# Decoder layer on one core: eight buffers of sums in the last stage instead of four, four of them in attention's row buffers

## The chip, the cores and the metric

The kernel runs on one core of one Trainium2 chip. The metric is device time in microseconds of one execution. Three runs of the kernel before took 1240.48, 1241.49 and 1242.83 us; the median is 1241.49. One more execution was taken with a profile: it took 1238.99 us, and the span in its trace, from the first instruction to the last, is 1236.9 us. All times inside a run below count from the start of that span.

## The reference

One layer of a decoder with its layer norms behind the additions, on x of 32 batches x 256 rows x 256 columns, in float32:

```python
x = _layernorm(x + _L0_attn_ref(x, w_qkv, b_qkv, w_proj, b_proj))          # self attention, 8 heads of 32
x = _layernorm(x + _L0_xattn_ref(x, ctx_1024, mask, Wq, Wkv, Wo))          # 120 rows of context, 4 heads of 64
x = _layernorm(x + _L0_ffn_ref(x, router_w, w1, w2))                       # 8 experts, the best 2 for each row
```

The last line is the one that matters here. For each row the router picks two of eight experts; each expert is relu(row @ w1[e]) @ w2[e]; the two results, each times its weight, are added to the row, and the sum is normalized over its 256 columns: (y - mean) / sqrt(var + eps).

## The kernel before

The program is written out engine by engine, with semaphores between the engines; what stands in an engine's block runs in that order. It has three parts.

Attention, cross attention and the router run over 16 pairs of batches. At the end of a pair, GpSimd sends each row to the lists of the two experts that were chosen, in HBM. `a_rows` (3 units of 128 x 1024 float32: the rows with their residuals and the rows behind the first norm) and `x2` (2 units of 128 x 1032: the rows behind the second norm, as they are sent) are tiles of this part and are not used behind it.

The experts run over tiles of 256 rows of the lists, 71 in all. Each result is already weighted and has half of the row in it, so that the two results of a row add up to what is to be normalized. GpSimd writes them to `expert_results` in HBM, in the order of the tokens, the first choices of all rows ahead of the second choices. The tile `pads` (128 x 4128) holds rows that fill up the lists and is not used behind them.

The last stage, with which the change is concerned, runs over 16 groups of two batches (`C_GROUPS`), and four engines and two DMA queues work on a group:

- SP (`load_sums`, L611 to L614) loads the two results of each row: one DMA of 512 KB for each batch of the group, two for the group, into one of four places (`cy_of`, in the dead tiles of the experts' weights, named sb_w in the rows). The loads of the first four groups are issued at once. Those of group n+4 are issued when the sums of group n have been made: the first batch's on VectorE's sum, the second's on GpSimd's (`csum_ready`, L619 to L623).
- VectorE (`c_stats`, L1556 to L1573) adds the two results of the first batch into the group's buffer of sums, takes the statistics of the 2 x 2 x 256 columns (bn_stats, bn_aggr) and adds eps. The second batch's sum it awaits from GpSimd. `c_shift` (L1575) makes minus mean times inverse root. The order is `c_stats(n)`, then `c_shift(n - 1)`.
- GpSimd (`c_sum`, L1646) adds the two results of the second batch, and makes the inverse root of the variances by a power (L1660), a sum ahead: sum of group n+1, then power of group n.
- ScalarE (L1133 to L1142) normalizes in place with four activations, and issues the store of group n-1 (512 KB, `store_group`) behind the activations of group n.

The buffers of sums are four (`CQ = 4`), all in the dead tile `pads`, and group n uses number n % 4. The sums of group n therefore wait until the store of group n-4 has landed, on VectorE and on GpSimd (`cout_stored`, L1559 and L1649). The small tiles `cstats`, `cmv`, `cve`, `crstd` and `cshift` have four places each as well. SP ends by waiting for all stores.

Of the kernel before, what the change touches and what calls it, by code (L numbers as in the profile page):

```python
# [28 lines left out]
ALU = mybir.AluOpType  # L29
ACT = mybir.ActivationFunctionType  # L30
AX = mybir.AxisListType

P = 128
B, S, D = 32, 256, 256
# [6 lines left out]
T = S // P  # L41
NB = 2
PAIRS = B // NB
TT = NB * T
# [9 lines left out]
CB = 2  # L54
C_GROUPS = B // CB
CQ = 4
SLOTS = TOPK * B * S // ROWS + E
USED = SLOTS - 1
EARLY = 18
# [165 lines left out]
def build(nc, x, ctx_in, mask, w_qkv, b_qkv, w_proj, b_proj, w_q, w_kv, w_o, router_w, w1, w2, consts, out):  # L225
    x_pairs = x.rearrange("(q b) (p t) c -> q p b (t c)", b=NB, t=T)
    out_groups = out.rearrange("(n b) (p t) c -> n p b (t c)", b=CB, t=T)
# [7 lines left out]
    with ExitStack() as stack:  # L235
        def sb(name, shape, dt=F32):
            return stack.enter_context(nc.sbuf_tensor("sb_" + name, shape, dt))

        def sem(name):
            return stack.enter_context(nc.semaphore(name))  # L240
# [20 lines left out]
            for a, b in zip(split_at[:-1], split_at[1:])]  # L261
# [99 lines left out]

        cy_of = [w[:, :, :, :].rearrange("p e x f -> p (e x f)")
                 .rearrange("p (q j k f) -> p q j k f", q=CQ // 2, j=CB, k=TOPK) for w in (w1_sb, w2_sb)]
        csum = pads[:, :, :, :].rearrange("p e t c -> p (e t c)")[:, 0:CQ * CB * T * D]\
            .rearrange("p (q i c) -> p q i c", q=CQ, i=CB * T)
        cstats = sb("cstats", [P, CQ, CB * T, 6])
        cmv = sb("cmv", [P, CQ, CB * T, 2])
        cve = sb("cve", [P, CQ, CB * T])
        crstd = sb("crstd", [P, CQ, CB * T])
        cshift = sb("cshift", [P, CQ, CB * T])  # L370
        chalf = sb("chalf", [P, CB * T])

        psum = [stack.enter_context(nc.psum_tensor(f"bank{i}", [P, 512], F32)) for i in range(BANKS)]
# [65 lines left out]
        crstd_ready = sem("crstd_ready")  # L439
        cshift_ready = sem("cshift_ready")  # L440
        cout_ready = sem("cout_ready")
        cout_stored = [sem(f"cout_stored{i}") for i in range(CQ)]

# [68 lines left out]
        def _(sp):  # L514
# [104 lines left out]
            for n in range(C_GROUPS):  # L619
                if n + CQ < C_GROUPS:  # L620
                    for j in range(CB):
                        sp.wait_ge(csum_ready[j], n + 1)
                        load_sums(n + CQ, j)  # L623
            for q in range(CQ):
                sp.wait_ge(cout_stored[q], 16 * (C_GROUPS // CQ))

        @block.tensor
        def _(pe):
# [352 lines left out]
        def _(act):  # L981
# [145 lines left out]

            def store_group(n):
                act.wait_ge(cout_ready, n + 1)
                act.dma_start(out_groups[n], csum[:, n % CQ, :, :].rearrange("p (b t) c -> p b (t c)", b=CB))\  # L1130
                   .then_inc(cout_stored[n % CQ], 16)

            for n in range(C_GROUPS):  # L1133
                q = n % CQ
                act.wait_ge(cshift_ready, n + 1)
                for i in range(CB * T):
                    last = nc.scalar.activation(csum[:, q, i, :], csum[:, q, i, :], ACT.Identity,  # L1137
                                                bias=cshift[:, q, i:i + 1], scale=crstd[:, q, i:i + 1])
                last.then_inc(cout_ready, 1)
                if n >= 1:  # L1140
                    store_group(n - 1)
# [3 lines left out]
        def _(dve):  # L1145
# [408 lines left out]


            def c_stats(n):  # L1556
                q = n % CQ
                if n >= CQ:
                    dve.wait_ge(cout_stored[q], 16 * (n // CQ))  # L1559
                dve.wait_ge(cy_loaded[q * CB], 16 * (n // CQ) + 16)  # L1560
                nc.vector.tensor_tensor(csum[:, q, 0:T, :].rearrange("p t c -> p (t c)"),
                                        cy_of[q // 2][:, q % 2, 0, 0, :], cy_of[q // 2][:, q % 2, 0, 1, :],
                                        ALU.add).then_inc(csum_ready[0], 1)
                for j in range(CB):
                    dve.wait_ge(csum_ready[j], n + 1)
                    for t in range(T):
                        i = j * T + t
                        nc.vector.bn_stats(cstats[:, q, i, :], csum[:, q, i, :]).then_inc(cstats_ready, 1)
                for i in range(CB * T):
                    dve.wait_ge(cstats_ready, n * (CB * T) + i + 1)  # L1570
                    nc.vector.bn_aggr(cmv[:, q, i, :], cstats[:, q, i, :]).then_inc(cmv_ready, 1)
                dve.wait_ge(cmv_ready, (n + 1) * (CB * T))
                nc.vector.tensor_scalar(cve[:, q, :], cmv[:, q, :, 1], 4.0 * EPS, None, ALU.add).then_inc(cve_ready, 1)  # L1573

            def c_shift(n):  # L1575
                q = n % CQ
                dve.wait_ge(crstd_ready, n + 1)
                nc.vector.scalar_tensor_tensor(cshift[:, q, :], cmv[:, q, :, 0], -1.0, crstd[:, q, :], ALU.mult,  # L1578
                                               ALU.mult).then_inc(cshift_ready, 1)
# [7 lines left out]
        @block.gpsimd  # L1587
        def _(pool):
            pool.wait_ge(setup_done, 1)
            due = pool.alloc_register("pool_due")  # L1590


            def mask_penalty(p, _):
                pool.reg_mov(due, 16 * p + 16)
                pool.wait_ge(setup_done, 1)
                pool.wait_ge(mask_loaded, due)
                nc.gpsimd.tensor_scalar(penalty[:, :, :].rearrange("p i m -> p (i m)"), mask_sb[:, :], -1.0, BIG,
                                        ALU.add, ALU.mult).then_inc(penalty_ready, 1)


            def x_bias(p, _):
                pool.wait_ge(x_loaded, 16 * p + 16)
                if not isinstance(p, int) or p:
                    pool.wait_ge(ln1_var, p * NB)
                nc.gpsimd.tensor_tensor(xb[:, :, :], x_tm[:, :, :], bproj[:, :].unsqueeze(1).broadcast_to([P, TT, D]),  # L1605
                                        ALU.add).then_inc(xb_ready, 1)

            def inverse_root(var, ready, k):
                def stage(p, b):
                    pool.wait_ge(var, p * NB + b + 1)  # L1610
                    nc.gpsimd.tensor_tensor(rstd[:, k, b * T:(b + 1) * T], var_eps[:, k, b * T:(b + 1) * T],  # L1611
                                            minus_half[:, :], ALU.pow).then_inc(ready, 1)
                return stage


            def copy_rows(p, _):
                pool.reg_mov(due, (p + 1) * TT)
                pool.wait_ge(setup_done, 1)
                pool.wait_ge(x2_ready, due)
                nc.gpsimd.tensor_copy(x2[:, 1, :, 0:D], x2[:, 0, :, 0:D]).then_inc(x2_copied, 1)  # L1620

            def send_rows(p, i):
                if i == 0:
                    pool.reg_mov(due, p + 1)
                    pool.wait_ge(setup_done, 1)
                    pool.wait_ge(x2_copied, due)
                    pool.wait_ge(place_ready, due)
                for k in range(TOPK):
                    pool.indirect_dma_start(lists, bass.IndirectOffsetOnAxis(ap=place[:, i, k:k + 1], axis=0),  # L1629
                                            x2[:, k, i, :], None).then_inc(rows_sent, 16)  # L1630

            def b_send(g, s):
                pool.reg_mov(due, HALF * g + s // 2 + 2)
                pool.wait_ge(setup_done, 1)
                pool.wait_ge(bempty[4 + s % 2], due)
                for t in range(T):
                    pool.indirect_dma_start(results, bass.IndirectOffsetOnAxis(ap=bdest[:, s, t:t + 1], axis=0),  # L1637
                                            by[:, s % SENDS, t, :], None).then_inc(by_sent[s % SENDS], 16)

            passes(pool, POOL_ORDER, POOL_TAIL, {"mask": mask_penalty, "xb": x_bias, "rs1": inverse_root(ln1_var, ln1_rstd, 0),  # L1640
                                      "rs2": inverse_root(ln2_var, ln2_rstd, 1), "copy": copy_rows, "send": send_rows},
                   {"bsend": at_slot(b_send)})
            b_passes(pool, [None, None, b_send])


            def c_sum(n):  # L1646
                q = n % CQ
                if n >= CQ:
                    pool.wait_ge(cout_stored[q], 16 * (n // CQ))  # L1649
                pool.wait_ge(cy_loaded[q * CB + 1], 16 * (n // CQ) + 16)  # L1650
                nc.gpsimd.tensor_tensor(csum[:, q, T:2 * T, :].rearrange("p t c -> p (t c)"),  # L1651
                                        cy_of[q // 2][:, q % 2, 1, 0, :], cy_of[q // 2][:, q % 2, 1, 1, :],
                                        ALU.add).then_inc(csum_ready[1], 1)

            c_sum(0)
            for n in range(C_GROUPS):
                if n + 1 < C_GROUPS:
                    c_sum(n + 1)
                pool.wait_ge(cve_ready, n + 1)
                nc.gpsimd.tensor_tensor(crstd[:, n % CQ, :], cve[:, n % CQ, :], chalf[:, :], ALU.pow).then_inc(crstd_ready, 1)  # L1660


_INS = ["x", "ctx_1024", "mask_BxSxS2_bf1", "L0_attn_w_qkv", "L0_attn_b_qkv", "L0_attn_w_proj", "L0_attn_b_proj",
# [41 lines left out]
```

## Time and profile before

| | us |
|---|---|
| median of three runs | 1241.49 (1240.48 to 1242.83) |
| profiled execution, whole | 1238.99 |
| its span | 1236.9 |
| last expert result computed by VectorE | 1153.7 |
| first load of the last stage issued by SP | 1159.0 |
| last store issued by ScalarE | 1233.6 |

The profile gives, for the span, busy times of each engine: TensorE 84%, VectorE 74%, ScalarE 67%, GpSimd 34%. These are means over three parts of different kinds. The last stage is the last 77.9 us, 6.3% of the span, and TensorE has no work in it. In a row of a timeline stand the start and the duration, the engine, the line, the operation, the tiles (out<-in), and in brackets how long the engine stood idle before and what ended that. "ACTq" and "SPq" are the queues of instructions that issue DMAs; how long the transfer takes is not in such a row.

### The profile page before, as it was taken

The page shows a single profiled execution, that of the slowest core. Times are in us where ns is not written, and L with a number is a line of the kernel's source. Part 1 is how long each engine was busy: PE and PEld are TensorE (multiplying, and loading weights), DVE is VectorE, ACT ScalarE, POOL GpSimd, SP SyncE. Part 2 cuts the span into 40 slices and gives each one's busy share as a digit, 9 for nine tenths or more (in the row PEclk, how much of TensorE's full clock was granted, in tenths as well). Part 3 has the DMA queues.
Part 4 walks back from the last instruction along what each step waited for, and adds up shares of the span by engine and source line. Part 5 has one row for each costly group of instructions (what it writes and reads, how often), then busy time and mean ns, then how long its engine had stood idle before and what let it go on. Part 6 is the DMA issues. An engine that isn't in the chain of part 4 may idle for free.

```text
span 1236.9 us, 33761 instructions
## 1 busy us (share of the span) xinstructions
PE 1035.4 (84%) x10984; PEld 853.6 (69%) x10985; DVE 913.2 (74%) x2604; ACT 832.5 (67%) x2543; POOL 418.8 (34%) x418
## 2 busy tenths in 40 slices
PE   3357999999999999999999999998796999999200
PEld 2335676777777767777677777775586999999200
DVE  3526587787786867868778778686878888888555
ACT  1545778878888788788887888876553555555145
POOL 0001022330431413414233043141256655555555
PEclk9568999999999999999999999998998999999655
DMA  3040000110101101101011010101336555554696
GB/s 106 1 154 27 2 28 27 44 55 11 53 34 35 53 13 48 59 11 53 26 41 54 11 53 34 44 28 64 96 99 206 156 159 164 156 163 149 225 386 247
DMA packets 59911, 104.33 MB, mean 84 GB/s; under 512 B 14224, under 2 KB 23184, under 8 KB 59856
## 3 DMA queue, kind: packets, MB, share of 16 engines
q1 hardware_dynamic: 39392, 59.37, 15.7%
q0 software_dynamic: 12960, 35.54, 7.9%
q10 hardware_dynamic: 7504, 8.73, 2.0%
q8 instruction: 30, 0.49, 0.2%
q14 instruction: 25, 0.20, 0.1%
HBM read 55.47 MB, written 48.14 MB: 84 GB/s over the span
## 4 chain that ended last, share of the span: by engine, by line
PE 67%; DVE 13%; ACT 6%; issue 6%; DMA 4%; POOL 3%; DVEq 0%; SPq 0%; ACTq 0%; POOLq 0%
PE bank L635 40%; PE bank L695 4%; ACT bank L1026 3%; PE bank L725 3%; PE bank L844 3%; DVE sb_nmax L1241 3%; PE bank L758 2%; PE bank L943 2%; PE bank L874 2%; PE bank L720 2%; POOL sb_pads L1651 2%; PE bank L864 1%; PE bank L889 1%; DMA sb_self_rows<-in_x 1%; PE bank L645 1%
## 5 line engine op out<-in xcount | busy, mean ns | idle before, releaser
L635 PE MATMUL bank<-sb_split_area 128*128 128x256 f32 (+1 forms) x1728 | 302.2, 328 | 14.3 <-DVE sb_split_area L1208 12.3
L635 PEld LDWEIGHTS bank<-sb_split_area 128*128 128x128 f32 x1728 | 253.8, 193 | 52.5 <-issue 19.4
L1026 ACT ACTIVATE bank<-bank,sb_nmax 128x256 f32<-128x256 f32 x512 | 231.4, 460 | 67.2 <-DVE sb_nmax L1241 67.2
L1629 POOL DMA_INDIRECT expert_rows<-sb_x,sb_place x128 | 126.4, 987 | 258.3 <-DVE sb_place L1436 222.1
L1637 POOL DMA_INDIRECT expert_results<-sb_w,sb_bdest x142 | 137.4, 967 | 92.2 <-DVE sb_w L1535 66.1
L1241 DVE TENSOR_REDUCE sb_nmax<-bank 128x2 f32<-128x512 f32 x256 | 158.8, 684 | 8.7 <-PE bank L695 7.9
L1611 POOL TENSOR_TENSOR sb_rstd<-sb_var_eps,sb_minus_half 128x2 f32<-128x2 f32 x64 | 47.9, 751 | 332.0 <-DVE sb_var_eps L1296 332.0
L1044 ACT ACTIVATE sb_w<-bank 128x512 f32<-128x512 f32 x256 | 133.4, 627 | 31.7 <-PE bank L725 31.7
L635 PE MATMUL bank<-sb_qk_area 128*128 128x256 f32 x852 | 120.2, 291 | 8.4 <-DVE sb_qk_area L1521 8.4
L635 PE MATMUL bank<-sb_split_area,sb_bhT 128*128 x852 | 115.9, 286 | 2.3 <-DVE sb_bhT L1526 2.2
L635 PEld LDWEIGHTS bank<-sb_qk_area 128*128 128x128 f32 x852 | 107.2, 192 | 9.0 <-DVE sb_qk_area L1521 8.9
L1026 ACT ACTIVATION_READ_ACCUMULATOR bank<-bank,sb_nmax 128x1 f32 x512 | 112.6, 220 | 0.0
L635 PEld LDWEIGHTS bank<-sb_split_area,sb_bhT 128*128 128x128 f32 x852 | 108.9, 193 | 3.1 <-issue 3.1
L1101 ACT CAST sb_qk_area<-bank 128x512 fp32r<-128x512 f32 x71 | 41.7, 587 | 88.6 <-PE bank L943 88.6
L1081 ACT ACTIVATE bank<-bank,sb_nmaxx 128x120 f32<-128x120 f32 x256 | 86.3, 344 | 13.0 <-DVE sb_nmaxx L1336 13.0
L695 PE MATMUL bank<-sb_qk_area 32*128 32x256 f32 x1536 | 64.8, 300 | 24.9 <-ACT bank L1026 14.1
L695 PEld LDWEIGHTS bank<-sb_qk_area 32*128 32x128 f32 x1536 | 52.4, 190 | 42.6 <-issue 42.6
L1224 DVE SCALAR_TENSOR_TENSOR sb_qk_area<-bank,sb_bqk,sb_qk_area 128x512 fp32r<-128x512 f32 x64 | 45.5, 747 | 46.1 <-ACT sb_qk_area L1001 46.1
L747 PE MATMUL bank<-sb_w,sb_self_rows 128*32 128x256 f32 x1024 | 69.8, 391 | 0.0
L725 PE MATMUL bank<-sb_qk_area 32*128 32x256 f32 x1536 | 68.0, 286 | 0.0
L1137 ACT ACTIVATE sb_pads<-sb_pads,sb_cshift,sb_crstd 128x256 f32<-128x256 f32 x64 | 33.1, 589 | 50.3 <-DVE sb_cshift L1578 50.3
L1605 POOL TENSOR_TENSOR sb_self_rows<-sb_self_rows,sb_bproj 128x1024 f32<-128x1024 f32 x16 | 38.2, 2387 | 78.8 <-DVE sb_chalf L1202 68.4
(191 smaller groups left out, 2049.1 us busy)
## 6 DMA issues: line engine op xcount, KB each, us to landing
sb_self_rows<-expert_rows SPq DMA_DIRECT2D x71, 258.0 KB, 2.8
sb_w<-expert_results SPq DMA_DIRECT2D x32, 512.0 KB, 5.6
sb_self_rows<-in_x SPq DMA_DIRECT2D x16, 512.0 KB, 3.3
out<-sb_pads ACTq DMA_DIRECT2D x16, 512.0 KB, 5.1
sb_w<-in_L_ffn_w SPq DMA_DIRECT2D x2, 2048.0 KB, 12.3
sb_ctx_tm<-in_ctx SPq DMA_DIRECT2D x16, 240.0 KB, 3.7
expert_results<-sb_w,sb_bdest POOLq DMA_INDIRECT x142
expert_rows<-sb_pads SPq DMA_DIRECT2D x1, 2064.0 KB, 8.6
```

The lines of the kernel that those rows point to most:

```text
L635: mm = pe.matmul(dst, lhs(a, c), rhs(b, c), start=(c == 0 and a == b), stop=(c == C - 1 and a == 1))
L695: mm = pe.matmul(bank(("s", arg, r))[:, t * S:(t + 1) * S], qkT[rows, x, g, b * S + t * P:b * S + (t + 1) * P], qkT[rows, y, C + g, b * S: ...
L725: mm = pe.matmul(bank(("z", arg, r))[:, k * S:(k + 1) * S], qkT[rows, x, C + g, b * S + k * P:b * S + (k + 1) * P], qkT[rows, y, g, b * S: ...
L747: mm = pe.matmul(bank(use)[HD * r:HD * (r + 1), g * S:(g + 1) * S], v_sb[:, b * T + k, h * HD:(h + 1) * HD], pT[:, (b * G + g) % 2, r, k * ...
L1026: last = nc.scalar.activation(ps[:, t * S:(t + 1) * S], ps[:, t * S:(t + 1) * S], ACT.Exp, bias=nmax[:, b, t, h:h + 1], accum_out=esum[:, ...
L1044: nc.scalar.activation(pT[:, (b * G + g) % 2, r, :], bank(use)[:, :], ACT.Exp).then_inc(*freed(use))
L1081: last = nc.scalar.activation(ps[:, n * M:(n + 1) * M], ps[:, n * M:(n + 1) * M], ACT.Exp, bias=nmaxx[:, b, i, g, t:t + 1], accum_out=esum ...
L1224: nc.vector.scalar_tensor_tensor(qkT[:, 1, j, :], bank(("qk", j))[:, :], bqk[:, j:j + 1], qkT[:, 0, j, :], ALU.add, ALU.subtract).then_inc ...
L1241: nc.vector.tensor_reduce(nmax[:, b, :, R * g + r], bank(use)[:, :].rearrange("p (t s) -> p t s", t=T), AX.X, ALU.max, negate=True).then_i ...
L1611: nc.gpsimd.tensor_tensor(rstd[:, k, b * T:(b + 1) * T], var_eps[:, k, b * T:(b + 1) * T], minus_half[:, :], ALU.pow).then_inc(ready, 1)
L1629: pool.indirect_dma_start(lists, bass.IndirectOffsetOnAxis(ap=place[:, i, k:k + 1], axis=0), x2[:, k, i, :], None).then_inc(rows_sent, 16)
L1637: pool.indirect_dma_start(results, bass.IndirectOffsetOnAxis(ap=bdest[:, s, t:t + 1], axis=0), by[:, s % SENDS, t, :], None).then_inc(by_s ...
```

## The change

The buffers of sums become eight (`CS = 8`), with buffer n % 8 for group n. The first four stay in `pads`, three are the units of `a_rows`, and the eighth is the first unit of `x2` (its first 1024 columns). The waits on `cout_stored` are for the store of group n-8, so that the sums of the first eight groups have none. The small tiles get eight places each. The places of the loaded results stay four, and what SP waits for ahead of a load stays as it was. Every engine's instructions stand in the same order as before, with the same shapes but for one memset at the start (`cve`, 32 columns for 16); other tiles are named and other semaphores waited for. At the end SP waits for eight semaphores instead of four.

```diff
+CS = 8
...
-        csum = pads[:, :, :, :].rearrange("p e t c -> p (e t c)")[:, 0:CQ * CB * T * D]\
-            .rearrange("p (q i c) -> p q i c", q=CQ, i=CB * T)
-        cstats = sb("cstats", [P, CQ, CB * T, 6])
...
+        in_pads = pads[:, :, :, :].rearrange("p e t c -> p (e t c)")
+        csum_units = [in_pads[:, q * CB * T * D:(q + 1) * CB * T * D] for q in range(4)] + \
+            [a_rows[:, k, :, :].rearrange("p t c -> p (t c)") for k in range(3)] + \
+            [x2[:, 0, :, :].rearrange("p t c -> p (t c)")[:, 0:TT * D]]
+
+        def csum(n):
+            return csum_units[n % CS].rearrange("p (i c) -> p i c", i=CB * T)
+
+        cstats = sb("cstats", [P, CS, CB * T, 6])
...
-        cout_stored = [sem(f"cout_stored{i}") for i in range(CQ)]
+        cout_stored = [sem(f"cout_stored{i}") for i in range(CS)]
...
-            for q in range(CQ):
-                sp.wait_ge(cout_stored[q], 16 * (C_GROUPS // CQ))
+            for q in range(CS):
+                sp.wait_ge(cout_stored[q], 16 * (C_GROUPS // CS))
...
             def store_group(n):
                 act.wait_ge(cout_ready, n + 1)
-                act.dma_start(out_groups[n], csum[:, n % CQ, :, :].rearrange("p (b t) c -> p b (t c)", b=CB))\
-                   .then_inc(cout_stored[n % CQ], 16)
+                act.dma_start(out_groups[n], csum(n).rearrange("p (b t) c -> p b (t c)", b=CB))\
+                   .then_inc(cout_stored[n % CS], 16)
...
             def c_stats(n):
-                q = n % CQ
-                if n >= CQ:
-                    dve.wait_ge(cout_stored[q], 16 * (n // CQ))
-                dve.wait_ge(cy_loaded[q * CB], 16 * (n // CQ) + 16)
-                nc.vector.tensor_tensor(csum[:, q, 0:T, :].rearrange("p t c -> p (t c)"),
-                                        cy_of[q // 2][:, q % 2, 0, 0, :], cy_of[q // 2][:, q % 2, 0, 1, :],
+                q = n % CS
+                if n >= CS:
+                    dve.wait_ge(cout_stored[q], 16 * (n // CS))
+                dve.wait_ge(cy_loaded[n % CQ * CB], 16 * (n // CQ) + 16)
+                nc.vector.tensor_tensor(csum(n)[:, 0:T, :].rearrange("p t c -> p (t c)"),
+                                        cy_of[n % CQ // 2][:, n % 2, 0, 0, :], cy_of[n % CQ // 2][:, n % 2, 0, 1, :],
                                         ALU.add).then_inc(csum_ready[0], 1)
...
             def c_sum(n):
-                q = n % CQ
-                if n >= CQ:
-                    pool.wait_ge(cout_stored[q], 16 * (n // CQ))
-                pool.wait_ge(cy_loaded[q * CB + 1], 16 * (n // CQ) + 16)
+                q = n % CS
+                if n >= CS:
+                    pool.wait_ge(cout_stored[q], 16 * (n // CS))
+                pool.wait_ge(cy_loaded[n % CQ * CB + 1], 16 * (n // CQ) + 16)
```

## Rows read from the trace of the kernel before

**Rows 1.** Stretches of the last stage: length, busy us by engine, PEclk, DMA share, GB/s.
```profile
core 0: us, PE busy (x) PEld busy (x) DVE busy (x) ACT busy (x) POOL busy (x), PEclk, DMA share, GB/s
1159.00:1236.90 77.90, 0.00 (x0) 0.00 (x0) 45.69 (x176) 33.07 (x64) 42.77 (x32) 0.50 0.87 323
...
1159.00:1162.00 3.00, 0.00 (x0) 0.00 (x0) 0.00 (x0) 0.00 (x0) 0.00 (x0) 0.50 0.51 182
1162.00:1190.00 28.00, 0.00 (x0) 0.00 (x0) 17.97 (x66) 10.37 (x20) 14.62 (x12) 0.50 1.05 392
1190.00:1218.00 28.00, 0.00 (x0) 0.00 (x0) 18.41 (x75) 12.44 (x24) 18.96 (x14) 0.50 1.02 371
1218.00:1236.90 18.90, 0.00 (x0) 0.00 (x0) 9.31 (x37) 10.26 (x20) 9.20 (x7) 0.50 0.45 174
```

**Rows 2.** Waits from 1159 us: us in total, times, longest us.
```profile
POOL sb_pads L1651 <- DMA out<-sb_pads: 20.7, 10, 5.8
DVE sb_pads L1561 <- DMA out<-sb_pads: 14.4, 10, 4.6
POOL sb_pads L1651 <- DMA sb_w<-expert_results: 8.9, 3, 6.4
DVE sb_pads L1561 <- DMA sb_w<-expert_results: 8.8, 1, 8.8
```

**Rows 3.** Timeline of GpSimd: sums of groups 2, 4, 5, 9, 13, 15.
```profile
1169.91 1.62 POOL L1651 TENSOR_TENSOR sb_pads<-sb_w 128x512 f32<-128x512 f32 x1 [0.44 <-DMA sb_w<-expert_results]
...
1181.19 1.77 POOL L1651 TENSOR_TENSOR sb_pads<-sb_w 128x512 f32<-128x512 f32 x1 [5.76 <-DMA out<-sb_pads]
...
1183.91 1.25 POOL L1651 TENSOR_TENSOR sb_pads<-sb_w 128x512 f32<-128x512 f32 x1
...
1202.45 1.77 POOL L1651 TENSOR_TENSOR sb_pads<-sb_w 128x512 f32<-128x512 f32 x1 [1.68 <-DMA out<-sb_pads]
...
1219.43 1.77 POOL L1651 TENSOR_TENSOR sb_pads<-sb_w 128x512 f32<-128x512 f32 x1 [1.51 <-DMA out<-sb_pads]
...
1226.41 1.77 POOL L1651 TENSOR_TENSOR sb_pads<-sb_w 128x512 f32<-128x512 f32 x1 [1.43 <-DMA out<-sb_pads]
```

**Rows 4.** Timeline of VectorE: sums of groups 4 and 9, shifts of 8 and 14.
```profile
1181.14 0.69 DVE L1561 TENSOR_TENSOR sb_pads<-sb_w 128x512 f32<-128x512 f32 x1 [4.62 <-DMA out<-sb_pads]
...
1202.41 0.69 DVE L1561 TENSOR_TENSOR sb_pads<-sb_w 128x512 f32<-128x512 f32 x1 [1.28 <-DMA out<-sb_pads]
...
1205.40 0.15 DVE L1578 SCALAR_TENSOR_TENSOR sb_cshift<-sb_cmv,sb_crstd 128x4 f32<-128x4 f32 x1
...
1229.36 0.16 DVE L1578 SCALAR_TENSOR_TENSOR sb_cshift<-sb_cmv,sb_crstd 128x4 f32<-128x4 f32 x1
```

**Rows 5.** Timeline of ScalarE and its queue: group 8, store 7; the last activations and store.
```profile
1205.59 0.60 ACT L1137 ACTIVATE sb_pads<-sb_pads,sb_cshift,sb_crstd 128x256 f32<-128x256 f32 x1 [2.35 <-DVE sb_cshift L1578]
1205.60 0.38 ACTq L1130 DMA_DIRECT2D out<-sb_pads  x1
...
1230.06 2.06 ACT L1137 ACTIVATE sb_pads<-sb_pads,sb_cshift,sb_crstd 128x256 f32<-128x256 f32 x4
...
1233.62 0.38 ACTq L1130 DMA_DIRECT2D out<-sb_pads  x1
```

**Rows 6.** DMA from 1178 to 1182: q10 has the stores, q1 the loads.
```profile
DMA packets 843, 1.63 MB, mean 408 GB/s; under 512 B 46, under 2 KB 46, under 8 KB 843
...
q10 hardware_dynamic: 416, 0.82, 52.7%
q1 hardware_dynamic: 427, 0.81, 52.5%
```

**Rows 7.** DMA issues of the stage: count, KB each, median us to landing.
```profile
sb_w<-expert_results SPq DMA_DIRECT2D x32, 512.0 KB, 5.6
...
out<-sb_pads ACTq DMA_DIRECT2D x16, 512.0 KB, 5.1
```

**Rows 8.** The memset at the start (L1174): duration in ns, start in us.
```profile
L1174 DVE MEMSET sb_cve<- x1: 72/72/72, 18.0 to 18.0; 128x16 f32 x1
```

More of the change, by code:

```diff
@@ L363, in build @@
                  .rearrange("p (q j k f) -> p q j k f", q=CQ // 2, j=CB, k=TOPK) for w in (w1_sb, w2_sb)]
-        csum = pads[:, :, :, :].rearrange("p e t c -> p (e t c)")[:, 0:CQ * CB * T * D]\
-            .rearrange("p (q i c) -> p q i c", q=CQ, i=CB * T)
-        cstats = sb("cstats", [P, CQ, CB * T, 6])
[L367 to L370, printed above, removed]
+        in_pads = pads[:, :, :, :].rearrange("p e t c -> p (e t c)")
[5 more added lines that the diff above has]
+        cstats = sb("cstats", [P, CS, CB * T, 6])
+        cmv = sb("cmv", [P, CS, CB * T, 2])
+        cve = sb("cve", [P, CS, CB * T])
+        crstd = sb("crstd", [P, CS, CB * T])
+        cshift = sb("cshift", [P, CS, CB * T])
         chalf = sb("chalf", [P, CB * T])
@@ L1129, in store_group @@
                 act.wait_ge(cout_ready, n + 1)
-                act.dma_start(out_groups[n], csum[:, n % CQ, :, :].rearrange("p (b t) c -> p b (t c)", b=CB))\
-                   .then_inc(cout_stored[n % CQ], 16)
+                act.dma_start(out_groups[n], csum(n).rearrange("p (b t) c -> p b (t c)", b=CB))\
+                   .then_inc(cout_stored[n % CS], 16)
             for n in range(C_GROUPS):
-                q = n % CQ
+                q = n % CS
                 act.wait_ge(cshift_ready, n + 1)
                 for i in range(CB * T):
-                    last = nc.scalar.activation(csum[:, q, i, :], csum[:, q, i, :], ACT.Identity,
+                    last = nc.scalar.activation(csum(n)[:, i, :], csum(n)[:, i, :], ACT.Identity,
                                                 bias=cshift[:, q, i:i + 1], scale=crstd[:, q, i:i + 1])
@@ L1567, in c_stats @@
                         i = j * T + t
-                        nc.vector.bn_stats(cstats[:, q, i, :], csum[:, q, i, :]).then_inc(cstats_ready, 1)
+                        nc.vector.bn_stats(cstats[:, q, i, :], csum(n)[:, i, :]).then_inc(cstats_ready, 1)
                 for i in range(CB * T):
@@ L1575, in c_shift @@
             def c_shift(n):
-                q = n % CQ
+                q = n % CS
                 dve.wait_ge(crstd_ready, n + 1)
@@ L1646, in c_sum @@
             def c_sum(n):
-                q = n % CQ
-                if n >= CQ:
-                    pool.wait_ge(cout_stored[q], 16 * (n // CQ))
-                pool.wait_ge(cy_loaded[q * CB + 1], 16 * (n // CQ) + 16)
-                nc.gpsimd.tensor_tensor(csum[:, q, T:2 * T, :].rearrange("p t c -> p (t c)"),
-                                        cy_of[q // 2][:, q % 2, 1, 0, :], cy_of[q // 2][:, q % 2, 1, 1, :],
+                q = n % CS
+                if n >= CS:
+                    pool.wait_ge(cout_stored[q], 16 * (n // CS))
+                pool.wait_ge(cy_loaded[n % CQ * CB + 1], 16 * (n // CQ) + 16)
+                nc.gpsimd.tensor_tensor(csum(n)[:, T:2 * T, :].rearrange("p t c -> p (t c)"),
+                                        cy_of[n % CQ // 2][:, n % 2, 1, 0, :], cy_of[n % CQ // 2][:, n % 2, 1, 1, :],
                                         ALU.add).then_inc(csum_ready[1], 1)
@@ L1659, in _ @@
                 pool.wait_ge(cve_ready, n + 1)
-                nc.gpsimd.tensor_tensor(crstd[:, n % CQ, :], cve[:, n % CQ, :], chalf[:, :], ALU.pow).then_inc(crstd_ready, 1)
+                nc.gpsimd.tensor_tensor(crstd[:, n % CS, :], cve[:, n % CS, :], chalf[:, :], ALU.pow).then_inc(crstd_ready, 1)
 _INS = ["x", "ctx_1024", "mask_BxSxS2_bf1", "L0_attn_w_qkv", "L0_attn_b_qkv", "L0_attn_w_proj", "L0_attn_b_proj",
```

## The prediction

> **What bounds the kernel now.** I read the rows in the order of the stretch that the change touches. The last stage begins when SP issues the first load of expert results, at 1159.0 us, and ends with the span at 1236.9. A table of that stretch [rows 1] shows no engine near its limit: over the 77.9 us VectorE is busy 45.69, ScalarE 33.07, GpSimd 42.77, that is 2.86, 2.07 and 2.67 us for each of the 16 groups, while a group takes 77.9 / 16 = 4.9. The DMA engines tell another story in three parts: from 1162 to 1190 they are full (share 1.05, 392 GB/s), from 1190 to 1218 nearly so (1.02, 371 GB/s), and in the last 18.9 us they stand at 0.45 and 174 GB/s, with all loads in. So the reader is to see a stage that is bound by transfers up to 1218 and by something else after.
>
> The table of waits says by what [rows 2]: GpSimd's sum waits 20.7 us in ten places for a store of the output, VectorE's sum 14.4 us in the same ten; for loads they wait 8.9 and 8.8 us, nearly all of it at the start. The timelines show the loop [rows 3 to 5]. GpSimd's sum of group 4 stands idle for 5.76 us, until the store of group 0 has landed at 1181.1, and VectorE's for 4.62. Later, sum 9 starts at 1202.45, the shift of group 8 stands behind it in VectorE's program and ends at 1205.55, ScalarE starts group 8 at 1205.59 and only then issues the store of group 7, 3.15 us after that sum. A store takes 5.1 us from issue to landing in the median [rows 7], and its landing frees the buffer of sum 11. So two groups take 3.15 + 5.1 = 8.25 us and a little for the wake-ups, 4.2 us each: from sum 9 to sum 13 (1202.45 to 1219.43) it is 16.98 / 4 = 4.25. The loads run ahead of this loop. At 1218 the last of them has come in, but sum 13 starts at 1219.43 and sum 15 at 1226.41, both behind a store. That is the idle end.
>
> **The change part by part.** No instruction goes, comes or moves on any engine; what changes is the tile that a sum is kept in and what it waits for.
>
> *The waits.* Sums 4 to 7 lose the wait on a store altogether, sums 8 to 15 wait for the store of eight groups before instead of four. With a group every 4 us, that store has 16 us more to land, against a median of 5.1; I cost these waits at nothing. What is late next is the load, since the four buffers of loaded results stay as they are. A load is asked for when the sum four groups before it has been made, so when sums follow their loads at once, three or four groups of loads are always asked for and the DMA engines have work up to the last load. The cost of the stage then is bytes.
>
> *The bytes up to the last load.* There are 32 loads and 16 stores of 512 KB, 0.524 MB each [rows 7]: 16.78 and 8.39 MB. The store of group n is issued 3.15 us after sum n+2 starts. At 392 GB/s a group (1.573 MB) takes 4.01 us, so a store lands 2 x 4.01 + 3.15 + 5.1 = 16.3 us after its sum starts. A sum starts some 1.2 us behind the bytes of its load: GpSimd's sum 2 waited to 1169.91 for the sixth load, 3.146 MB, when 3 x 0.182 + 7.91 x 0.392 = 3.65 MB had moved [rows 1, 3]; the 0.5 MB between are 1.3 us. So a store lands 17.5 us, 4.4 groups, behind its load. When the bytes of group 15 are in, stores 0 to 10 have landed and number 11 is about half through: 11.5 stores, 6.03 MB. Of 16.78 + 6.03 = 22.81 MB, 0.55 come before 1162. The other 22.26 MB at 392 GB/s take 56.8 us, and the last load ends at 1218.8, half a microsecond or so from where it ends now.
>
> *The rate.* It is the term that counts, and I take the 392 GB/s of the 28 us in which the engines had work all the time. One end above is the 408 GB/s of 1178 to 1182, where loads and stores shared the engines evenly, 0.81 and 0.82 MB [rows 6]: 54.6 us, last load at 1216.6. The end below is the 371 GB/s of the second stretch: 60.0 us, 1222.0. I take the middle because the changed stage will be as full as the first stretch, and because the even mix of both kinds moved faster there than loads alone did.
>
> *From the last load to the end.* Sum 15 now starts at 1226.41 and the span ends at 1236.9, 10.5 us later: sum, statistics, the shift of group 14 at 1229.36, ScalarE's eight activations of groups 14 and 15, the last store at 1233.62 and its landing [rows 3 to 5]. This chain stays. It could lose 0.5 us where GpSimd sums without VectorE beside it (1.25 us at 1183.91, 1.77 in most other places); I leave that out. The 4.5 stores that are left at the last load are 2.36 MB; in the 11.7 us of wake-up and chain they need 202 GB/s, which is half of what the engines move when full.
>
> *The sum.* 1218.8 + 1.2 + 10.5 = 1230.5 us for the end of the span, against 1236.9: 6.4 us less. With 408 GB/s it is 1228.3 (8.6 less), with 371 it is 1233.7 (3.2 less). The profiled execution of before took 1238.99 us around a span of 1236.9, and would take 1232.6; the median of the runs is 2.5 us higher than that execution, and what is timed is a median, so I take the 6.4 from 1241.49: 1235.1 us.
>
> *The small edits.* The memset of one of the small tiles doubles from 16 to 32 columns, 72 ns now [rows 8]; it can cost at most another 72 ns at the start. SP's final waits go from four to eight, and all but the last are on stores that landed earlier. The new buffers lie in tiles that attention filled; their last readers ran long before 1159, and nothing waits for them in this stage. That stores from them are as fast as from the old ones I take from the old ones, as no row shows it.
>
> **The rivals.**
>
> *The memory, not the waiting, is the limit when loads and stores mix.* For it: the second stretch has a share of 1.02, so its engines look full, and yet moves only 371 GB/s. Then the changed stage runs at 371 or less from the start of the stores on, and the end is at 1233.7 us or later: 1238.3 us of time, or down to nothing at 352 GB/s, where 22.26 MB take the 63.2 us that bring the end back to 1236.9. Against it: 408 GB/s at an even mix [rows 6], and the loads in the second stretch were asked for late, one at a time, behind sums that stood still, so that each had to start up anew. The Trainium skill, in "DMA: Bandwidth & Descriptors", section "Where 436 GB/s comes from", states that for transfers between HBM and SBUF the HBM side binds at about 358 GB/s. By that figure the sum would be 1162 + 62.2 + 11.7 = 1235.9, a gain of 1.0 us; this case's trace does not agree, with 392 GB/s over 28 us.
>
> *The rest of the stores does not fit under the tail.* Stores that have more buffers may queue up, so that more than 4.5 of them are left at the last load. If six were left, 3.15 MB, and they moved at the 174 GB/s of the present tail, they would take 18.1 us, and the stage would end where it ends now: no change, 1241.5. Against it: with an even share a store queue empties faster than loads can feed it, as a group needs twice as many bytes loaded as stored; and the 174 GB/s are those of engines with nothing to do.
>
> *Slower.* Stores issued earlier take half of the engines from loads that are on the path now, which they could not while the stage waited for stores. If this mixing costs memory time (a load behind a store behind a load), the rate falls below both stretches. The point from which it decides is the 352 GB/s above. At 340 GB/s the last load ends at 1227.5 and the span at 1239.2, 2.3 us later than now: 1243.8. For it speaks only that the mixed stretch was the slower of the two.
>
> **How the numbers follow.** My forecast gets 0.70, with its own range from 1232.9 (8.6 us less) to 1238.3 (3.2 less). The memory as limit gets 0.15, the stores under the tail 0.10, slower 0.05. A difference under 0.2%, 2.5 us, is about what a measurement of this kernel cannot tell from none; the shown runs lie 2.35 us apart. Of the memory rival about two thirds lie above that, so faster gets 0.70 + 0.11 = 0.81, the same 0.04 + 0.10 = 0.14, slower 0.05. For 8 in 10 I go from 1232.5 to 1239.5: the whole range of the forecast, and of the first rival what still gains 2 us.
>
> **What would show it.** Right: GpSimd's and VectorE's sums wait for loads of expert results and hardly for stores; sums follow each other by about 4.0 us up to the last; the DMA share stays at 1.05 and the rate near 392 GB/s from 1162 to about 1218; the last sum starts near 1220 and the span ends 10.5 us behind it. Wrong: a rate of 371 or less in that stretch (first rival or slower), stores that land in 10 us or more and a DMA that stays full behind the last load (second), or waits on stores that are still there.

## The result, and the profile after

The changed kernel took 1229.67 us (median of five runs, 1227.81 to 1233.58), the kernel before on the same chip 1240.48 (five runs, 1238.89 to 1242.83). The ratio is 0.9921, with a 95% interval from 0.9902 to 0.9939: 9.8 us less, 7.6 to 12.2. (The ratio is taken over all runs; the two medians lie 10.8 us apart.) The forecast was 1235.1, 6.4 us less, and its range began at 1232.5. The direction was right, the gain is larger than forecast, and the time lies below the range.

The span of the profiled execution is 1226.6 us, 10.3 less than before. The queue of SP shows where the last stage begins, in the kernel before and after (start, us over which the issues extend):

```profile
1159.01 54.33 SPq L613 DMA_DIRECT2D sb_w<-expert_results  x32
```

```profile
1156.76 46.73 SPq L620 DMA_DIRECT2D sb_w<-expert_results  x32
```

So 2.2 us of the 10.3 came ahead of the stage, in a part whose instructions are the same but for one memset. The stage itself, from this issue to the end of the span, went from 77.9 us to 69.8: 8.1 less. "Stage" means this below.

The table of stretches of the kernel after, with the columns of [rows 1]:

```profile
1156.76:1226.60 69.84, 0.00 (x0) 0.00 (x0) 43.79 (x176) 33.06 (x64) 38.04 (x32) 0.50 0.95 361
...
1159.76:1174.00 14.24, 0.00 (x0) 0.00 (x0) 11.61 (x42) 4.15 (x8) 10.07 (x8) 0.50 1.05 389
1174.00:1215.80 41.80, 0.00 (x0) 0.00 (x0) 30.23 (x125) 23.69 (x46) 24.73 (x22) 0.50 1.05 406
1215.80:1226.60 10.80, 0.00 (x0) 0.00 (x0) 1.95 (x11) 5.23 (x11) 3.24 (x3) 0.50 0.54 204
```

The DMA engines are full to the last load, and the idle end has shrunk from 18.9 us to 10.8. Up to 1174 there are loads alone, at 389 GB/s; from the first store on it is 406.

The waits of the sums in the kernel after, which answer to [rows 2] (us in total, times, longest):

```profile
POOL sb_pads L1658 <- DMA sb_w<-expert_results: 15.0, 7, 6.7
...
DVE sb_pads L1568 <- DMA sb_w<-expert_results: 9.0, 1, 9.0
POOL sb_a_rows L1658 <- DMA sb_w<-expert_results: 6.7, 5, 2.0
...
POOL sb_x L1658 <- DMA sb_w<-expert_results: 4.5, 2, 2.5
```

No sum waits for a store any more; GpSimd's wait for loads, in seven, five and two places. The last three sums, which stood at 1219.43 and later in [rows 3], now follow the loads (GpSimd's timeline after, groups 14 and 15):

```profile
1212.28 1.27 POOL L1658 TENSOR_TENSOR sb_a_rows<-sb_w 128x512 f32<-128x512 f32 x1 [1.32 <-DMA sb_w<-expert_results]
...
1216.58 1.26 POOL L1658 TENSOR_TENSOR sb_x<-sb_w 128x512 f32<-128x512 f32 x1 [2.05 <-DMA sb_w<-expert_results]
```

The issues of DMAs after, with the median us from issue to landing, beside [rows 7]: the loads are now asked for long ahead, so that one takes 12.6 us instead of 5.6, and a store takes 6.7 us in the median of all sixteen instead of 5.1.

```profile
sb_w<-expert_results SPq DMA_DIRECT2D x32, 512.0 KB, 12.6
out<-sb_pads ACTq DMA_DIRECT2D x8, 512.0 KB, 6.9
out<-sb_a_rows ACTq DMA_DIRECT2D x6, 512.0 KB, 5.1
```

### The profile page after: what moved, and what is told of

Same layout as the page of the kernel before. It is cut to its first block, busy times and chain, and to the rows that moved or that the text cites. A ratio compares the mean times of both kernels' runs of the same rounds, so it can differ in the third digit from the quotient of the medians.

```text
span 1226.6 us, 33755 instructions
## 1 busy us (share of the span) xinstructions
PE 1034.0 (84%) x10984; PEld 852.6 (70%) x10985; DVE 911.8 (74%) x2604; ACT 832.6 (68%) x2543; POOL 414.5 (34%) x418
## 4 chain that ended last, share of the span: by engine, by line
PE 68%; DVE 14%; DMA 7%; ACT 6%; issue 4%; POOL 1%; DVEq 0%; ACTq 0%; SPq 0%; POOLq 0%
PE bank L642 40%; PE bank L702 4%; DMA sb_w<-expert_results 4%; ACT bank L1033 3%; PE bank L732 3%; PE bank L851 3%; DVE sb_nmax L1248 3%; PE bank L765 2%; PE bank L950 2%; PE bank L881 2%; PE bank L727 2%; PE bank L871 1%; PE bank L896 1%; PE bank L652 1%; DMA sb_self_rows<-in_x 1%
## 5 line engine op out<-in xcount | busy, mean ns | idle before, releaser
L1062 ACT CAST sb_split_area<-bank 128x512 fp32r<-128x512 f32 x64 | 37.3, 583 | 39.3 <-PE bank L896 24.1
## 6 DMA issues: line engine op xcount, KB each, us to landing
sb_w<-expert_results SPq DMA_DIRECT2D x32, 512.0 KB, 12.6
```

## The experiments

The theory: the stage is bound by the bytes that must move up to the last load, at the rate of full DMA engines, plus a chain of some 10 us behind it. The rivals: the places of the new buffers make the gain; each further buffer brings a share; the transfers were starved and any deeper queue helps; latencies or the engines' own pace bound it. All stages and ends of loads below are taken from the profile of each run, from the first load's issue; "last load" is the end of its last packet. Stores are counted in whole ones of 512 KB.

| kernel | first load issued | stage | last load | stores moved by then |
|---|---|---|---|---|
| before | 1159.0 | 77.9 | 58.7 | 9.6 |
| after | 1156.8 | 69.8 | 59.1 | 11.9 |
| four buffers, new places | 1159.0 | 78.6 | 60.1 | 10.0 |
| five buffers | 1161.4 | 69.9 | 59.3 | 11.8 |
| eight places for loads, four sums | 1155.5 | 80.1 | 55.3 | 8.0 |
| an eighth of the stores' bytes | 1159.5 | 58.3 | 47.1 | |
| after, again | 1158.6 | 69.6 | 59.0 | 11.9 |
| stores later (lag three) | 1157.0 | 67.3 | 56.6 | 9.8 |
| stores sooner (lag none) | 1158.8 | 71.3 | 60.0 | 12.6 |
| eight places for loads, eight sums | 1160.9 | 69.5 | 58.9 | 11.7 |
| lag four | 1157.2 | 66.6 | 55.6 | 8.9 |
| lag five | 1161.1 | 75.4 | 53.7 | 5.8 |
| lag four, last store in halves | 1161.6 | 66.5 | 55.7 | 9.0 |

**Four buffers in the new places.**

```diff
-CS = 8
+CS = 4
...
+        csum_units = csum_units[4:]
```

> Four buffers of sums as in the kernel before, but in the four new places (three units of a_rows, one of x2) and none in pads. Stage = from the first load of expert results to the end of the span: 77.9 us before, 69.8 us with eight. If the number of buffers makes the gain: 77.9 us, within 0.7. If the places make part of it (stores or sums faster there): shorter by that part, 76 us or less. If the new places are slower and eight buffers hide that: 79 us or more.

Measured: 78.6 us. Its waits (us, times, longest):

```profile
POOL sb_a_rows L1659 <- DMA out<-sb_a_rows: 17.3, 7, 5.6
DVE sb_a_rows L1569 <- DMA out<-sb_a_rows: 13.0, 7, 4.4
...
POOL sb_x L1659 <- DMA out<-sb_x: 4.2, 3, 1.6
```

The waits on stores are those of before, in other tiles: 17.3 + 4.2 us on GpSimd, in ten places, against 20.7. The places make no gain; the number does. The 0.7 us over the 77.9 are more than the 0.2 us by which the changed kernel repeated below, so these places may cost a little; one profile does not settle it.

**Five buffers.**

```diff
-CS = 8
+CS = 5
```

> Eight buffers cut to five (the four in pads and one unit of a_rows). By the theory of bytes a store lands 16 to 18 us behind its sum, 4.1 to 4.6 groups of 3.9 us, so a fifth buffer is just enough: 69.8 to 71 us for the stage, against 69.8 with eight and 77.9 with four, and few waits on stores. If the gain grows with each buffer (rival: the depth is used up), about 75 to 76 us, a quarter of the way.

Measured: 69.9 us, with waits on stores of 5.7 us on GpSimd in three places. One more buffer than before does it; the other three bring nothing here. The rival of a share for each buffer falls.

**Eight places for loaded results, four buffers of sums.**

```diff
-CQ = 4
-CS = 8
+CQ = 8
+CS = 4
...
+        cy_units = [w[:, k * CY:(k + 1) * CY] for w in in_weights for k in range(2)] + \
+            [split_area[:, k * CY:(k + 1) * CY].bitcast(F32) for k in range(4)]
```

> Four buffers of sums as before, but eight places for loaded results instead of four (four more in the dead area of split weights), so that loads are asked for eight groups ahead. Theory: the 371 GB/s of the second half before came from loads that were asked for too late, but the end was set by the loop of stores; so the loads now run at about 405 GB/s and end earlier, by 1212 or so on the scale of before, and the stage stays at 77.9 us or grows by up to 2, since stores land later among more loads. Rival (transfers starved, any deeper queue helps): the stage falls to 72 to 75 us.

Measured: the last load ends at 55.3 us, where some 53 were expected, and the stage takes 80.1, 0.2 over the most that was. Its stretches (columns of [rows 1]):

```profile
1173.00:1210.50 37.50, 0.00 (x0) 0.00 (x0) 19.29 (x81) 14.57 (x29) 19.22 (x14) 0.50 1.04 397
1210.50:1235.60 25.10, 0.00 (x0) 0.00 (x0) 15.27 (x56) 14.34 (x28) 14.64 (x11) 0.50 0.43 168
```

The 371 GB/s of the second stretch before become 397, so it was no limit of the memory: with the same loop of stores and more loads asked for ahead, the engines move more. And it buys nothing, since the loop of four buffers still spaces the sums; the idle end is 25.1 us long. The rate stayed under the 405 expected, as stores here leave gaps in which loads go alone: from 1180 to 1184 the engines moved 392 GB/s with 0.04 MB of stores, from 1184 to 1188 409 with 0.68 MB.

**An eighth of the stores' bytes.**

```diff
-                act.dma_start(out_groups[n], csum(n).rearrange("p (b t) c -> p b (t c)", b=CB))\
+                act.dma_start(out_groups[n][0:16], csum(n)[0:16].rearrange("p (b t) c -> p b (t c)", b=CB))\
```

> Eight buffers, but each store writes only 16 of 128 partitions, an eighth of its bytes (7.34 MB of the 25.17 MB left out; 14/16 of the output is not written). By the theory of bytes the last load ends some 45 to 47 us after the first is issued, at 389 GB/s, and the stage takes 56 to 59 us, 11 to 14 less than 69.8. If the engines' own pace (2.8 us a group) takes over, not below 55. If the stage is bound by latencies or by the engines already, 67 us or more.

Measured: 58.3 us; most of the output is left unwritten. Its stretch of loads:

```profile
1163.00:1206.00 43.00, 0.00 (x0) 0.00 (x0) 40.25 (x154) 24.96 (x49) 37.73 (x29) 0.50 1.05 389
```

Bytes bound the changed stage: with 7.34 MB less it loses 11.5 us. Loads nearly alone go at 389 GB/s here too. VectorE is busy 40.25 of 43 us, so the engines' own pace is close below.

**The changed kernel again.** Nothing edited.

> The changed kernel once more, unaltered. The first load of the last stage was issued at 1159.0, 1156.8, 1159.0, 1161.4, 1155.5 and 1159.5 us in the six profiles so far, over kernels that are the same up to there but for one memset. If that is spread from run to run, it may come anywhere from 1155 to 1162 here, and the stage, from that load to the end of the span, is 69.8 us again, within 0.3. If the change itself makes the part ahead of the stage 2.2 us shorter, it comes at 1156.8 again.

Measured: stage 69.6 us, first load at 1158.6. The stage repeats within 0.2 us, its start does not: over the kernel before and all that were run, the same up to there but for the one memset, it lies between 1155.5 and 1161.6. The 2.2 us of the first pair lie within that spread, and the changed kernel itself started its stage 1.8 us later this time; they are no gain of the change. The times of this comparison are 1231.79 us (four runs) against 1238.98 (seven), ratio 0.9945, 0.9924 to 0.9967: 6.8 us less, where the first gave 9.8. The two intervals overlap from 0.9924 to 0.9939, 7.6 to 9.4 us, and the 8.1 us of the stage lie in it.

**Stores later, by a lag of three.**

```diff
-                if n >= 1:
-                    store_group(n - 1)
+                CATCH = C_GROUPS - 3
+                if n < CATCH:
+                    due_stores = [n - 3]
+                elif n == CATCH:
+                    due_stores = [n - 3, n - 2, n - 1]
+                else:
+                    due_stores = [n - 1]
+                for m in due_stores:
+                    if m >= 0:
+                        store_group(m)
```

> Eight buffers; ScalarE issues the store of group n-3 behind group n instead of n-1, up to group 12; behind group 13 it issues those of 10, 11 and 12, and then goes on as before. By the theory of bytes the order of loads and stores matters only through what is still to be stored at the last load: about 9.9 stores done by then instead of 11.9, the last load 2.5 us earlier, the rest of the stores hidden under the chain of the last sum: stage 67.3 us (66.8 to 68.3) against 69.8, 2 to 3 us less time. If a late store holds up the end or a buffer (rival): 70 to 73 us.

Measured: 67.3 us. The time is 1229.25 us against 1238.98, ratio 0.9921 (0.9904 to 0.9937), and 2.5 us under the changed kernel measured beside it; the intervals of these two overlap, so it is the stage that shows the gain. Two stores fewer are moved ahead of the last load, and that load ends 2.5 us earlier. That later stores make an earlier end speaks against latencies as the bound.

**Stores sooner.**

```diff
-                if n >= 1:
-                    store_group(n - 1)
-            store_group(C_GROUPS - 1)
+                store_group(n)
```

> Eight buffers; ScalarE issues the store of group n right behind its own activations instead of behind those of n+1. By the theory of bytes some 0.8 of a store more is moved ahead of the last load, which ends 1.0 us later, and the chain after it is the same: stage 70.5 to 71 us. If the landing of stores still counts anywhere: 69 us or less.

Measured: 71.3 us, the last load 0.9 us later, as expected; 0.3 us over the expected stage, in the chain behind the load. There ScalarE's queue now waits for its own activations ahead of each store, and its last ones start late (idle 0.46 us behind itself):

```profile
1224.59 2.07 ACT L1144 ACTIVATE sb_x<-sb_x,sb_cshift,sb_crstd 128x256 f32<-128x256 f32 x4 [0.46 <-ACT sb_a_rows L1144]
```

**Eight places for loads and eight for sums.** The edit of the third experiment, with `CS = 8`.

> Eight buffers of sums and eight places for loaded results. By the theory of bytes the engines of the DMA are full up to the last load already, so more loads ahead bring nothing: stage 69.8 us, within 0.7. If the loads run dry between groups and cost the rate: shorter, 68 us or less.

Measured: 69.5 us. The queue of loads does not run dry with four places.

**A lag of four, and of five.** The edit of lag three with n - 4 (n - 5), and the stores from there on behind group 13.

> As with the stores issued later, but n-4 behind group n up to 12, and 9 to 12 together behind group 13. By the theory of bytes: about 8.9 stores done at the last load, which ends at 55.3 us of the stage (56.6 with a lag of three); the 7.1 that are left are then just as long as the chain of the last sum, so the stage gains about 1 us more: 66.3 us (66 to 67.3). If the rest of the stores does not fit any more: 67.3 or longer.

> A lag of five groups: the store of group n is issued 3.2 us after sum n+6 starts and lands some 6 us later, 8.3 groups behind its sum, so that eight buffers are too few by a little and the waits on stores come back, on sums 8 and later; and 8 stores are left at the last load, more than the chain hides. Expected 67 to 69 us, longer than with a lag of four; waits on stores of a few us. If buffers and the tail still had room: 65 to 66 us.

Measured with four: 66.6 us; the time is 1227.38 us against 1240.17, ratio 0.9897 (0.9875 to 0.9919), together with the version with halves below the fastest of these kernels. With five: 75.4, far over the expected 67 to 69. I had reckoned with a small overshoot of the buffers. GpSimd's timeline with a lag of five shows the old loop (sums of groups 8, 10, 11):

```profile
1194.75 1.77 POOL L1666 TENSOR_TENSOR sb_pads<-sb_w 128x512 f32<-128x512 f32 x1 [5.51 <-DMA out<-sb_pads]
...
1203.17 1.77 POOL L1666 TENSOR_TENSOR sb_pads<-sb_w 128x512 f32<-128x512 f32 x1 [2.88 <-DMA out<-sb_pads]
...
1207.84 1.77 POOL L1666 TENSOR_TENSOR sb_pads<-sb_w 128x512 f32<-128x512 f32 x1 [1.92 <-DMA out<-sb_pads]
```

A store of group n is issued behind the sum of group n+1+lag and frees the buffer of group n+buffers. The loop is closed over buffers - lag - 1 groups: two before (4 - 1 - 1), three with five buffers, three with eight and a lag of four, which waits 6.1 us for stores on GpSimd, and two again with eight and a lag of five. From sum 8 to sum 15 (at 1223.47) that kernel needs 28.72 / 7 = 4.1 us each, as before, and ten stores are left at the last load. With three groups in the loop, 3.15 us and a landing of 6.9 make 10.1 / 3 = 3.4 us each, under the 3.9 that the bytes take; with two it would be 5.0 at that landing and is 4.1 to 4.25 with landings of 5.

**A lag of four, the last store in halves.**

```diff
+                    if n == C_GROUPS - 1 and i == T - 1:
+                        last.then_inc(cout_half, 1)
...
+                if n == C_GROUPS - 1:
+                    store_half(0)
-            store_group(C_GROUPS - 1)
+            store_half(1)
```

> A lag of four, and the last group is stored in two halves, the first as soon as its batch is normalized. If the end is set by the chain of the last sum, the last transfer is half as long: 0.7 us less than with a lag of four. If it is set by the queue of stores that are left (7.1 at the last load), no difference.

Measured: 66.5 us (1227.53 us, ratio 0.989, 0.987 to 0.9909), no difference. With a lag of four the end is no longer the chain of the last sum but the queue of stores, as the stretches of the lag of four show, where the engines are nearly full to the end:

```profile
1175.00:1212.00 37.00, 0.00 (x0) 0.00 (x0) 30.65 (x121) 22.92 (x45) 28.23 (x21) 0.50 1.05 401
1212.00:1223.80 11.80, 0.00 (x0) 0.00 (x0) 2.88 (x12) 6.00 (x12) 3.25 (x3) 0.50 0.92 343
```

## Why the prediction was right and where it was wrong

**What bounds the stage: right.** The wait on stores goes, the wait on loads takes its place, and the DMA engines are full to the last load. The loop of 8.25 us for two groups is shown by two other kernels: four buffers in other places, and eight with a lag of five, with 4.1 us a group from sum 8 to sum 15 in both.

**The bytes up to the last load: nearly right.** 11.9 stores were moved by then, where the working had 11.5; that is 0.5 us to the other side. The four places of loads were enough, as the kernel with eight shows.

**The rate: mis-sized.** This is the step of the sum that failed by most. I took 392 GB/s, the mean over 28 us of which the first half had loads alone. Split, that stretch of the kernel before reads (columns of [rows 1]):

```profile
1162.00:1176.00 14.00, 0.00 (x0) 0.00 (x0) 10.97 (x39) 4.10 (x8) 8.91 (x7) 0.50 1.05 389
1176.00:1184.00 8.00, 0.00 (x0) 0.00 (x0) 2.95 (x15) 2.12 (x5) 2.81 (x3) 0.50 1.05 398
1184.00:1190.00 6.00, 0.00 (x0) 0.00 (x0) 4.05 (x15) 4.15 (x8) 2.90 (x3) 0.50 1.05 390
```

The last of these had few stores, 0.52 of 2.34 MB. The changed stage is mixed from 1174 on, with 6.19 of 16.95 MB in stores, and mixed it moves 406 GB/s; the 408 of [rows 6], which stood as the upper bound, was the row of the right kind. With the 389 and 406 that were measured, the last load ended 0.7 us earlier after the first issue than forecast (59.1 against 59.8), although 0.4 of a store more had moved: the rate is worth 1.2 us.

**From the last load to the end: 1.0 us too long.** The sum started 0.7 us behind the load's last packet, not 1.2, and the end came 10.0 us behind the sum, not 10.5: the half microsecond of GpSimd alone (1.26 us for 1.77), which the working named and left out. Together the stage is 69.8 us where the working has 71.5.

**What the sum held still: the other step that failed.** The time lies 5.4 us under the forecast (1229.67 against 1235.1), and the stage accounts for 1.7 of them: 1.2 for the rate and 1.0 for the chain, less 0.5 for the bytes. The sum took all that lies ahead of the stage as unchanged and its 6.4 us from one median, 1241.49; the range had the 8.6 us of the upper rate below that median and nothing for the spread of executions. The other 3.7 us lie there. The kernel before has a median of 1240.48 over five runs, 1.0 lower, and the medians lie 10.8 us apart, 2.7 more than the stages. With the stage sized right, the same sum would have given 1233.4, inside the range; that the time fell below it is in this part chance. So is the nearness of the second comparison's 6.8 us to the forecast, as the stage was shorter by 8.3 there.

The start of the stage differs by 6 us between profiles, and much of that arises early: SP issues the fourth load of x at 165.15 us in the kernel before and at 163.03 in the one after, so that nearly all of the 2.2 us stood there already, and at 164.75 in the changed kernel run again. What sets the spread I did not settle.

**The rivals.** The memory as limit falls: 406 GB/s with loads and stores mixed, and 397 with the old loop and more loads ahead. By the Trainium skill's page "DMA: Bandwidth & Descriptors", section "Where 436 GB/s comes from", about 358 GB/s would have bound it; this trace does not agree, with 406. The Trainium skill's page "HBM Reference", section "Specifications (TRN2)", says that a core streaming alone measures well above the per-core share, and with that the trace agrees. The stores under the tail fall: 4.1 were left at the last load and fitted; only with a lag of four do 7.1 fill the end (0.92, 343 GB/s). The slower rival had a mixed rate under 352 GB/s; mixing is the faster of the two.

## What to carry to other kernels

When a stage waits for its own stores, count the groups between the issue of a store and the buffer that it frees (here buffers, less the lag of the store, less one); the loop's latency over that count, against the time of a group's bytes, tells how many buffers are enough, and here five were. Once transfers bound the stage, what counts is which bytes move ahead of the last load: stores held back until the chain behind it can hide them gained another 2.3 to 3.3 us of the stage, until, with a lag of five, the buffers were too few again. For a rate, read the row that has the same mix of loads and stores as the stage will have, not a mean over two kinds. And a range for the whole time needs the spread of the parts that the change does not touch, here wider than the error in the stage.

## What the runs showed of the hardware

Loads and stores together move more than loads alone through the same full DMA engines: 406 GB/s over 41.8 us against 389, with the same share of 1.05, and 389 again over 43 us where the stores were cut. With both queued they share evenly [rows 6]. Four buffers in other tiles gave 78.6 us for 77.9, so that the place of a buffer makes at most a small difference here.
